# Batch zero of the last feed forward moved among the scan steps of layer two's last batch

### What is the reference?

```python
# for each of 8 batches, x: [512, 256]
h = gelu(x @ up + gelu_b)              # up: [256, 1024], folded earlier in the kernel
o = x + h @ down + b_con + down_bias   # down: [1024, 256], folded earlier
out = layernorm(o)
# before it, layer two's scan, for each batch, channel and state n:
h[t] = exp(delta[t] * A[n]) * h[t-1] + delta[t] * B[t, n] * u[t]
y[t] = sum_n h[t, n] * C[t, n]
```

### What was edited?

The feed forward of batch zero no longer runs in `last_layer`. Its transposes, hidden blocks and second product are put after steps 5 to 16 of TensorE in the last scan batch, its column copies and Gelus after steps 6 to 13 of ScalarE, and its two sums after steps 18 and 21 of VectorE. Its hidden blocks use free tiles (`w_in`, `xT`, `g_cols`). Both weight matrices are loaded during that batch, up behind the spread of chunk one, down ahead of the spread of chunk three. The two bias rows are added to each other once, and their sum is added to a batch's rows once the transposes of it are made; statistics are taken by halves.

```diff
-            sb4("below", [P, 2 * C * L])
+            sb4("below", [P, 2 * C * L + K * L])
             f_up = sb4("f_up", [P, K, F])
+            sb4("between", [P, C * L + 2 * L])
...
+        PE_AT["ffn"], ACT_AT["ffn"], DVE_AT["ffn"] = (5, 6, 8, 10, 12, 14, 16), (6, 7, 9, 11, 13), (18, 21)
...
+        def early_hidden(f):
+
+            if f < 4:
+                return w_in[:, f // 2, (f % 2) * L:(f % 2 + 1) * L]
+            return xT[:, f - 4, :] if f < 6 else g_cols[:, f - 6, :]
...
                     store_chunk(g, c)
+                    if g == 2 * B - 1 and c == C - 1:
+                        sp.wait_ge(dd_stored[c], 32 * sum(by_dma(i, c) for i in range(g + 1)))
+                        sp.dma_start(f_down[:, :, :].rearrange("p f d -> p (f d)"), down_dense).then_inc(f_down_loaded, 16)
+                        for h, name in enumerate(("b_con", "down_bias")):
+                            sp.dma_start(f_bias[:, h, :], hbm[name].broadcast_to([P, D])).then_inc(f_loaded, 16)
                     spread_chunk(g, c)
+                    if g == 2 * B - 1 and c == 1:
+                        sp.wait_ge(y_summed, GROUPS * g)
+                        sp.dma_start(f_up[:, :, :].rearrange("p k f -> p (k f)"), up_dense).then_inc(f_up_loaded, 16)
...
             def last_layer():
                 sp.wait_ge(y_summed, 2 * GROUPS * B)
-                for dst, src in (
-                    (f_up[:, :, :].rearrange("p k f -> p (k f)"), up_dense),
-                    (f_down[:, :, :].rearrange("p f d -> p (f d)"), down_dense),
-                    (f_bias[:, 0, :], hbm["b_con"].broadcast_to([P, D])),
-                    (f_bias[:, 1, :], hbm["down_bias"].broadcast_to([P, D])),
-                ):
-                    sp.dma_start(dst, src).then_inc(f_loaded, 16)
-                with sp.Fori(0, B // 2) as h:
+                def load_rows(h, s):
+                    ge_alone(sp, norm_done, 2 * B + 2 * h + s + 1)
+                    sp.wait_ge(f_rows_free, 2 * h + s + 1)
+                    sp.dma_start(f_rows[:, s, :, :].rearrange("p i d -> p (i d)"),
+                                 batch_rows(2 * h + s)).then_inc(f_rows_loaded[s], 16)
+
+                sp.sem_inc(f_rows_loaded[0], 16)
+                load_rows(0, 1)
+                with sp.Fori(1, B // 2) as h:
                     for s in range(2):
-                        ge_alone(sp, norm_done, 2 * B + 2 * h + s + 1)
-                        sp.wait_ge(f_rows_free, 2 * h + s + 1)
-                        sp.dma_start(f_rows[:, s, :, :].rearrange("p i d -> p (i d)"),
-                                     batch_rows(2 * h + s)).then_inc(f_rows_loaded[s], 16)
+                        load_rows(h, s)
...
+                        if lay and b == B - 1:
+                            if s == ACT_AT["ffn"][0]:
+                                for k in range(K):
+                                    act.wait_ge(fT_ps, k + 1)
+                                    nc.scalar.activation(xs[:, k, :], pj[:, k, :], ACT.Copy).then_inc(fT_sb, 1)
+                            for f in range(FB):
+                                if s == ACT_AT["ffn"][1 + f // 2]:
+                                    act.wait_ge(fh_ps, f + 1)
+                                    nc.scalar.activation(early_hidden(f), pj[:, f % 2, :], ACT.Gelu,
+                                                         bias=gelu_b[:, f:f + 1]).then_inc(fh_sb, 1)
...
+                act.wait_ge(y_summed, 2 * GROUPS * B)
...
-                take_columns(0)
-                hidden(0)
...
+                    if g > B:
+                        pe.wait_ge(fy_free, 2 + i // 2 + 1)
...
+            def early_network(g, n):
+
+                if n == 0:
+                    pe.sem_inc(fy_free, 2)
+                    pe.wait_ge(z_sb, C * (g + 1))
+                    pe.wait_ge(norm_done, norm_no("mamba", 1, 0) + 1)
+                    for k in range(K):
+                        for i in range(TT):
+                            m = nc.tensor.transpose(pj[:, k, i * P:(i + 1) * P], x[:, i, k * P:(k + 1) * P], ident[:, :])
+                        m.then_inc(fT_ps, 1)
+                elif n <= FB // 2:
+                    pe.wait_ge(fT_sb, K)
+                    pe.wait_ge(f_up_loaded, 16)
+                    for f in (2 * n - 2, 2 * n - 1):
+                        if f >= 2:
+                            pe.wait_ge(fh_sb, f - 1)
+                        for k in range(K):
+                            m = nc.tensor.matmul(pj[:, f % 2, :], f_up[:, k, f * P:(f + 1) * P], xs[:, k, :],
+                                                 start=(k == 0), stop=(k == K - 1))
+                        m.then_inc(fh_ps, 1)
+                else:
+                    pe.wait_ge(fh_sb, FB)
+                    pe.wait_ge(f_down_loaded, 16)
+                    j = n - FB // 2 - 1
+                    for i in (2 * j, 2 * j + 1):
+                        for f in range(FB):
+                            m = nc.tensor.matmul(pj[:, j, (i % 2) * D:(i % 2 + 1) * D],
+                                                 early_hidden(f)[:, i * P:(i + 1) * P], f_down[:, f, :],
+                                                 start=(f == 0), stop=(f == FB - 1))
+                    m.then_inc(fy_ps, 1)
...
+                            for n in range(7):
+                                if s == PE_AT["ffn"][n]:
+                                    early_network(g, n)
...
-                    pe.sem_inc(f_rows_free, 2)
-                    pe.wait_ge(f_loaded, 64)
-                    rows_T(0, 0)
+                    pe.sem_inc(f_rows_free, 3)
+                    rows_T(1, 0)
...
-                products(0, 0, 0, False)
...
+                            for j in range(2):
+                                if s == DVE_AT["ffn"][j]:
+                                    add_network(0, j)
...
-                with dve.Fori(0, B) as p:
+                dve.wait_ge(f_loaded, 32)
+                nc.vector.tensor_tensor(out=f_bias[:, 0, :], in0=f_bias[:, 0, :], in1=f_bias[:, 1, :],
+                                        op=ALU.add).then_inc(f_bias_made, 1)
+                dve.wait_ge(f_bias_made, 1)
+
+                def add_bias(p):
+                    r = rows(p, 0, TT)
+                    nc.vector.tensor_tensor(out=r, in0=r, in1=f_bias[:, 0:1, :].broadcast_to([P, TT, D]),
+                                            op=ALU.add).then_inc(f_added, 1)
+                    ge_alone(dve, f_added, p + 1)
+
+                def finish(p, added):
+                    g = 3 * B + p
                     for j in range(2):
-                        dve.wait_ge(fy_ps, 2 * p + j + 1)
-                        r = rows(p, 2 * j, 2)
-                        nc.vector.tensor_tensor(out=r, in0=r,
-                                                in1=banks[6 + j][:, :].rearrange("p (i d) -> p i d", d=D),
-                                                op=ALU.add).then_inc(fy_free, 1)
-                    dve.wait_ge(fy_free, 2 * p + 4)
-                    r = rows(p, 0, TT)
-                    for half_ in range(2):
-                        nc.vector.tensor_tensor(out=r, in0=r,
-                                                in1=f_bias[:, half_:half_ + 1, :].broadcast_to([P, TT, D]),
-                                                op=ALU.add).then_inc(f_added, 1)
-                        ge_alone(dve, f_added, 2 * p + half_ + 1)
-                    norm_stats(p, 3 * B + p)
-                    norm_apply(p, 3 * B + p)
+                        if not added:
+                            add_network(p, j)
+                        ge_alone(dve, fy_free, 2 * p + 3 + j)
+                        for i in (2 * j, 2 * j + 1):
+                            s = nc.vector.bn_stats(out=stats[:, i, :], in_=rows(p, i, 1).rearrange("p o d -> p (o d)"))
+                    s.then_inc(stat_done, 1)
+                    ge_alone(dve, stat_done, g + 1)
+                    for i in range(TT):
+                        s = nc.vector.bn_aggr(out=mv[:, i, :], in_=stats[:, i, :])
+                    s.then_inc(var_ready, 1)
+                    norm_apply(p, g)
+
+                add_bias(0)
+                finish(0, True)
+                with dve.Fori(1, B) as p:
+                    dve.wait_ge(fT_ps, K * p + K)
+                    add_bias(p)
+                    finish(p, False)
+
+            def add_network(p, j):
+                dve.wait_ge(fy_ps, 2 * p + j + 1)
+                r = rows(p, 2 * j, 2)
+                nc.vector.tensor_tensor(out=r, in0=r, in1=banks[6 + j][:, :].rearrange("p (i d) -> p i d", d=D),
+                                        op=ALU.add).then_inc(fy_free, 1)
 
             mamba(0)
             experts()
```

(6 more changed lines are left out.)

### Where does the old version spend its time?

How to read it: one execution, slowest core, us unless ns; L and a number is a source line. 1 busy time by engine, 2 the same in 40 slices (tenths; PEclk the granted TensorE clock), 3 DMA queues, 4 the chain that set the end, 5 groups by cost and what they waited for, 6 DMA issues and landing times. The chain is left out here.

```text
span 2568.9 us, 27931 instructions
## 1 busy us (share of the span) xinstructions
PE 1852.4 (72%) x8792; PEld 908.7 (35%) x8792; DVE 1882.0 (73%) x1463; ACT 1313.2 (51%) x2458; POOL 1875.4 (73%) x1018
## 2 busy tenths in 40 slices
PE   6766767677676443999995657676776767449997
PEld 2112222222222222888882111222222222116665
DVE  4999999999999962000035999999999999991222
ACT  5756667575666511222233565665756667442221
POOL 3999999999999927870004989999999999980000
PEclk9887978889797666999997868787787978669999
DMA  6664544635455235876534443536354544612000
GB/s 176 169 156 108 129 101 102 150 91 132 105 116 133 64 97 188 300 267 202 185 118 119 97 119 89 134 75 161 83 128 102 125 124 95 135 41 78 33 33 25
DMA packets 193376, 313.89 MB, mean 122 GB/s; under 512 B 32081, under 2 KB 83665, under 8 KB 190946
## 3 DMA queue, kind: packets, MB, share of 16 engines
q1 hardware_dynamic: 187010, 285.09, 43.3%
q0 software_dynamic: 6240, 27.27, 2.9%
HBM read 251.99 MB, written 56.10 MB: 120 GB/s over the span
## 5 line engine op out<-in xcount | busy, mean ns | idle before, releaser
L579 POOL TENSOR_TENSOR dbu<-du_rep,rows_bc 128x1024 f32<-128x1024 f32 x512 | 1193.5, 2358 | 96.4 <-DVE du_rep L1452 44.6
L1398 DVE TENSOR_TENSOR_SCAN ring<-ring,dbu 128x1024 f32<-128x1024 f32 x384 | 876.4, 2282 | 19.4 <-ACT ring L825 18.6
L825 ACT ACTIVATE ring<-delta_rep,a_neg 128x512 f32<-128x512 f32 (+1 forms) x1024 | 658.3, 674 | 0.8
L1408 DVE TENSOR_TENSOR prod<-ring,rows_bc 128x1024 f32<-128x1024 f32 x384 | 470.2, 1224 | 13.2
L1161 PE MATMUL y<-prod,stack 128*32 128x512 f32 x2048 | 333.1, 782 | 124.0 <-POOL prod L591 99.2
L823 ACT ACTIVATE ring<-zero_col 128x1 f32<-128x1 f32 x512 | 87.5, 171 | 588.8 <-DVE prod L1408 537.1
L591 POOL TENSOR_TENSOR prod<-dbu,rows_bc 128x1024 f32<-128x1024 f32 x128 | 301.7, 2357 | 22.7 <-DVE dbu L1398 22.6
L1398 DVE TENSOR_TENSOR_SCAN dbu<-ring,dbu 128x1024 f32<-128x1024 f32 x128 | 291.9, 2280 | 33.0 <-ACT ring L825 30.0
L1157 PE MATMUL y<-u,skip 32*32 32x512 f32 x512 | 106.2, 913 | 239.8 <-DVE prod L1408 208.0
L1601 DVE TENSOR_TENSOR yt<-pj,b 128x512 f32<-128x512 f32 x23 | 15.9, 692 | 329.2 <-PE pj L1291 329.2
L1089 PE MATMUL pj<-xs,taps 32*32 32x509 f32 (+3 forms) x1792 | 201.3, 591 | 9.3 <-ACT xs L757 9.3
(11 more groups left out here) (198 smaller groups left out, 2569.1 us busy)
## 6 DMA issues: line engine op xcount, KB each, us to landing
delta_rep<-chunk_scratch SPq DMA_DIRECT2D x248, 256.0 KB, 4.5
du_rep<-chunk_scratch SPq DMA_DIRECT2D x248, 256.0 KB, 7.5
w<-in_W SPq DMA_DIRECT2D x46, 1024.0 KB, 5.6
rows_bc<-xdbl_scratch SPq DMA_DIRECT2D x256, 128.0 KB, 3.1
chunk_scratch<-delta SPq DMA_DIRECT2D x62, 256.0 KB, 2.1
chunk_scratch<-du SPq DMA_DIRECT2D x62, 256.0 KB, 2.4
bf_w<-in_up_w POOLq DMA_DIRECT2D x7, 1024.0 KB, 8.6
bf_w<-in_down_w POOLq DMA_DIRECT2D x7, 1024.0 KB, 7.3
```

The source lines that it names most:

```text
L579: nc.gpsimd.tensor_tensor(out=dbu[:, t % DBU, :, :], in0=du_rep[:, c % 2, i:i + 1, :].broadcast_to([P, 2, L]), in1=rows_bc[:, 0, 2 * j:2 * ...
L825: a = nc.scalar.activation(ring[:, s % 2, i, i:L], delta_rep[:, c % 2, q, i:L], ACT.Exp, scale=a_neg[:, c, q, 2 * j + i:2 * j + i + 1])
L1398: nc.vector.tensor_tensor_scan(out=term if by_pool(t) else decay, data0=decay, data1=term, initial=0.0, op0=ALU.mult, op1=ALU.add).then_in ...
L1408: nc.vector.tensor_tensor(out=prod[:, s % PRODS, :, :], in0=ring[:, s % 2, :, :], in1=rows_bc[:, 1, 2 * j:2 * j + 2, :], op=ALU.mult).then ...
```

### How fast was the old version?

| | |
|---|---|
| median of 3 runs | 2571.01 us (2567.12 to 2572.83) |
| the profiled execution's own time | 2571.03 us |
| its span | 2568.9 us |
| most of layer two's last scan batch, 2215 to 2316 us | 101 us: PE busy 43.16, DVE 95.97, ACT 46.21, POOL 83.39; granted PE clock 0.65 |
| 2340 to 2370 us, inside the feed forward | 30 us: PE busy 30.00, DVE 7.00, ACT 7.02, POOL 2.14; granted PE clock 1.00 |
| second product of one batch (L1370, 64 matmuls, in the chain) | 13.81 us |
| a Gelu of 128x512 (L993) | 0.69 us |
| a table load of ScalarE | 1.28 us |
| statistics of four row blocks (L1457 on `x`) | 1.41 us |
| one add of a product to `x` (L1666) | 0.69 us |

### Did it help?

The edit saved 1.0% of the run time.

The changed kernel takes 2541.93 us (median of 4 runs, 2541.20 to 2543.64). The kernel before, run beside it, has a median of 2569.07 us; the ratio is 0.9898 (95% interval 0.9882 to 0.9914), so it is faster by about 27 us.

A forecast was written before the change was run, and what follows sets the result against it. It took TensorE to bound the tail and VectorE the scan batch before it, with ScalarE's in-order decays able to stop the scan. 2571.0 - 31.5 + 16 = 2555.5 us, range 2546 to 2566.

The forecast's parts named there:

- The direction: Whole kernel: the change makes it faster by over 0.2%, chance 0.88; within 0.2%, 0.08; slower by over 0.2%, 0.04.
- what left the tail: After the last scan: one batch of 28.4 us, two bias adds of 1.24 us, half the statistics; together about 31.5 us.
- What the scan gives back: Last scan batch: stalls and added work from the early network of batch zero return about 16 us in all.
- The first stall: Scan begun at 2232 us: decays wait behind weights, first hidden pair (6.9 us), two Gelus and Exp reload; 7 us.
- The second product that holds up a state sum: Last scan batch: down weights wait for the last chunk, so this 13.8 us product ends late; 4 us.
- the chain of lateness: Last scan batch: the last chunk's input, ready at 2247 before, comes some 9 us later, and the down weights wait.
- The three later pairs: Last scan batch: hidden block pairs after the first, each with two table loads, cost about 3 us in all.
- Two sums with `x`: Last scan batch: two adds of 0.69 us cost 1.4 us.
- The way to the other side: Early network all at half clock, weights late, Gelus waiting, scan stopped: over 32 us back, about 2577 us; slower, chance 0.04.

### Why was the prediction wrong?

**The direction, and what left the tail: right.** The forecast took one batch of 28.4 us and about 3 us of bias adds and statistics off the end, 31.5 us together. The tail measured 31.5 us less. With the moved batch alone, and the bias adds put back, the kernel was still 22.7 us faster than before (2547.1 us), and the stretch from the last matmul to the end was 13.3 us again in place of 10.1 us. The main cause of the measured 27 us is this: a batch of the tail, where TensorE was busy 30.00 of 30 us, now runs in a scan batch where TensorE was busy 43 of 101 us, and that batch grew by only 4.8 us.

**What the scan gives back: wrong, 16 us forecast and 4.8 us measured.** The forecast's own terms, 7, 3, 4 and 1.4 us, add up to 15.4 us; it rounded them up to 16. The mechanism stands. What failed is the size of two terms, the first stall of the scan and the late state sum:

- *The first stall, forecast 7 us: VectorE waited 1.39 us.* The forecast had ScalarE's list hold the decays behind the first two Gelus, and these behind TensorE and the weights. With the up weights issued one chunk later, VectorE waited 18.71 us in that place. That ScalarE's queue is strictly first in, first out is what the Trainium skill states (PSUM — Partial Sum Buffer, "Engine vs sequencer instructions"); the trace agrees with those 18.71 us. Two inputs of the term were off. First, the pair of hidden blocks took 3.6 us and not 6.9: I had read TensorE's pace from the kernel before, where it was busy 2.47 us from 2222 to 2230 us and its clock was 0.50 from 2230 to 2234 us, and took it to be the same with the new work there. In the changed kernel TensorE is busy without a break from 2218 to 2222 us, the clock rises in that stretch, and it is 1.00 from 2222 to 2234 us. The rise begins within a state sum, ahead of the early network, so the new work did not cause it; why it came there and not in the kernel before stays open. With every early product done twice, which takes as long as once at half clock, VectorE's first wait was 4.95 us, 3.6 us more, so a slow first pair would have cost about the 3.3 us that lie between 6.9 and 3.6. Second, the up weights landed at 2224.1 us; forecast were 2228 to 2230 us, which is 2226 to 2228 us on this trace, as its batch begins 2.2 us earlier. That is 2 to 4 us too late.
- *The second product that holds up a state sum, forecast 4 us: nothing.* The down weights came in time for a start at 2253.0 us, with 2.3 us of waiting, and TensorE went through both halves and began the next state sum at 2268.7 us; the product of VectorE that needs it started at 2275.2 us, without a wait. The step at fault is the chain of lateness: the forecast carried 9 us of earlier delay into the last chunk, and 0.3 us were there: the chunk's input was ready 37.9 us behind scan 1, before 37.6 us. That the place is sensitive is shown by the run with doubled products, where this wait was 5.68 us.
- *The three later pairs, forecast 3 us: 1.9 us.* VectorE waited 0.81 us behind the second pair, not at all behind the third and 1.10 us behind the fourth. With Identity in the place of the early Gelus, so without eight table loads, these waits and the first one were gone and the batch was 3.6 us shorter. So the waits behind the later pairs come from the table loads, as forecast.
- *Two sums with `x`, forecast 1.4 us.* About 1.2 us remained in the run without the table loads.

**The way to the other side.** A network at half clock behind late weights was said to give back over 32 us and to end at about 2577 us; by the forecast's own numbers 32 us give 2571.5 us, and 2577 us would take 37.5 us. The run with the weights one chunk later came part of the way: its scan batch grew by 22.1 us over the kernel before (120.45 - 98.33), half clock in the first blocks included, and the kernel was still faster, 2558.1 us.

### What carries over to other kernels?

Here a batch of 28.4 us, moved from a stage where its engine is the limit into one where that engine idles, cost 4.8 us in its new place. It costs little as long as no list of another engine has to stand still for it; so look first at what stands behind it in each in-order list, and when its data lands. Do not price the new work by the clock of the half-idle stretch that it is to fill, and do not count on the full clock either: here the first three pairs of hidden blocks ran at full clock and the last one at half. Price it at both, and ask which of its products another engine waits for: in the changed kernel ScalarE waited for the first pair only. Where functions of two table sets alternate in the engine that feeds the limit, count the loads against that engine's slack per step.

### What was not expected of the hardware?

TensorE's clock in a half-idle stretch was no guide to its clock once the stretch was filled: in 2230 to 2234 us it was 0.50 before and 1.00 after, and in the run with doubled products it went from 0.55 (2218 to 2222 us, TensorE busy 4.00 of 4 us) to 1.00 right behind it. With the weights one chunk later, after 8 us with hardly a matmul, it stood at 0.50, and the first 4 us of full work still ran at 0.50. And in the changed kernel, after 2.88 us without a matmul, the last pair of hidden blocks ran at half clock: 6.64 us, against 3.6 us for the first.

A change of the function costs ScalarE less than might be feared. In the changed kernel the load of 1.28 us at 2228.66 us ends at 2229.94 us and the next decays begin at 2229.95 us. The Trainium skill (ScalarE: Activation LUTs, "What ACT_TABLE_LOAD costs") states about 1283 ns for the load, which the trace shows, and a drain of about 1380 ns with it for every switch; no such gap stands behind or ahead of the load here, and the measurement decides.
